# Slots of two new by eight old fields, and dense layers in two halves, in a kernel of pair interactions

**Trace summary.** The page is one execution under the profiler, slowest core; times in us unless marked ns, Lnnn a source line. Parts: engine busy times, 40 slices in busy tenths (PEclk is TensorE's granted clock), DMA queues, the critical chain, the costliest instruction groups (busy, mean ns, idle before and its releaser), DMA issues.

```text
span 836.7 us, 22861 instructions
## 1 busy us (share of the span) xinstructions
PE 776.1 (93%) x7372; PEld 513.0 (61%) x7372; DVE 735.4 (88%) x963; ACT 728.6 (87%) x5664; POOL 488.3 (58%) x527
## 2 busy tenths in 40 slices
PE   2498989999999999999999999999999999999995
PEld 1455646666566656666576665666566665667664
DVE  1399999898998999899998989989898999989882
ACT  0389998898989999798988989889998989989794
POOL 7877776565665666556565666656565565653000
PEclk9699999999999999999999999999999999999998
DMA  4671111111111111111111111111111111100000
GB/s 116 208 237 29 29 27 27 20 25 22 25 22 22 26 22 25 22 22 26 23 26 20 23 25 24 24 20 26 22 25 25 20 25 23 26 20 16 1 2 0
DMA packets 27129, 28.62 MB, mean 34 GB/s; under 512 B 13562, under 2 KB 14595, under 8 KB 27011
## 3 DMA queue, kind: packets, MB, share of 16 engines
q0 software_dynamic: 16384, 16.81, 10.3%
q1 hardware_dynamic: 10626, 10.37, 4.0%
HBM read 27.14 MB, written 0.01 MB: 32 GB/s over the span
## 4 chain that ended last, share of the span: by engine, by line
PE 52%; DVE 22%; ACT 11%; issue 10%; POOL 3%; DMA 1%; DVEq 1%; POOLq 0%
PE T L511 17%; PE T L500 13%; PE psE L460 11%; ACT prod L343 10%; PE psZ L524 8%; DVE prod_t L392 7%; DVE z L423 5%; DVE prod L410 5%; POOL E L285 3%; DVE prod L415 2%; DVE prod L412 2%; PE psE L445 1%; DVE prod L416 1%; PE T L460 1%; PE psE L455 1%
## 5 line engine op out<-in xcount | busy, mean ns | idle before, releaser
L343 ACT ACTIVATE prod<-prod 128x64 f32<-128x64 f32 x2752 | 658.1, 245 | 8.8 <-DVE prod L410 4.9
L285 POOL DMA_INDIRECT E<-tbl,idx x512 | 483.1, 944 | 277.6 <-DVE prod_t L392 80.0
L343 ACT ACTIVATION_READ_ACCUMULATOR prod<-prod 128x1 f32 x2752 | 526.2, 191 | 0.0
L511 PE MATMUL T<-kst,eT 64*128 64x512 f32 (+5 forms) x1920 | 330.4, 459 | 23.7 <-DVE prod L410 9.1
L392 DVE TENSOR_TENSOR prod_t<-T,eT 128x1024 f32<-128x1024 f32 x192 | 233.1, 1214 | 51.5 <-PE T L500 51.5
L410 DVE TENSOR_TENSOR prod<-T,E 128x1024 f32<-128x1024 f32 x192 | 230.4, 1213 | 14.9 <-PE T L511 14.6
L511 PEld LDWEIGHTS T<-kst,eT 64*128 64x128 f32 x1920 | 170.6, 188 | 101.4 <-issue 56.8
L500 PEld LDWEIGHTS T<-eT,kst 64*128 64x128 f32 x3072 | 192.1, 189 | 61.1 <-issue 37.4
L500 PE MATMUL T<-eT,kst 64*128 64x128 f32 x3072 | 223.3, 285 | 1.3 <-DVE prod_t L392 1.1
L423 DVE TENSOR_REDUCE z<-prod 128x7 f32<-128x448 f32 (+1 forms) x320 | 185.7, 580 | 0.0
L524 PE MATMUL psZ<-prod_t,ones 128*32 128x256 f32 x1536 | 102.8, 385 | 0.0
(11 more groups left out here) (29 smaller groups left out, 127.7 us busy)
## 6 DMA issues: line engine op xcount, KB each, us to landing
E<-tbl,idx POOLq DMA_INDIRECT x512, 2.4
kst<-K_T SPq DMA_DIRECT2D x28, 256.0 KB, 5.2
w<-W_top SPq DMA_DIRECT2D x1, 1280.0 KB
kst<-K_T SPq DMA_DIRECT2D x4, 192.0 KB, 5.1
w<-W_top SPq DMA_DIRECT2D x1, 512.0 KB
z<-dense_ctx SPq DMA_DIRECT2D x16, 8.0 KB
idx<-ids SPq DMA_DIRECT2D x1, 240.0 KB, 6.2
y_out_dram<-y SPq DMA_DIRECT2D x7, 1.0 KB
```

Of the source, the lines that this page charges most:

```text
L285: nc.gpsimd.indirect_dma_start(out=E[:, u, f, :], out_offset=None, in_=tables[f], in_offset=bass.IndirectOffsetOnAxis(ap=idx[:, t, f:f + 1 ...
L343: last = nc.scalar.activation(x, x, ACT.Copy, accum_out=z[:, t % 2, Z_AT[s] + m:Z_AT[s] + m + 1])
L511: last = nc.tensor.matmul(T[:, s_ring(t, s), x * BANK + m * D:x * BANK + (m + w) * D], eT[rows, t % 2, i // 2, :], kst[rows, at + m * D:at ...
```

**Starting point.**

| | us |
|---|---|
| median of three runs | 839.43 (838.61 to 839.77) |
| the profiled execution | 838.47 |
| its span | 836.65 |
| first tile, VectorE's first slot to its last | 18.39 to 79.22 |
| second tile | 79.22 to 124.85 |
| an even and an odd tile of the middle | 50.50 and 48.04 |
| last tile | 766.62 to 819.30 |

**Task.**

```python
e = jnp.stack([tbl_0[ids[:, 0]], ..., tbl_31[ids[:, 31]]], axis=1)
p = e[:, ROW_IDX]; q = e[:, COL_IDX]          # 496 pairs
z = jnp.einsum('bne,hne,bnh->bn', p, kernel, q)
h = jnp.concatenate([z, dense_ctx], axis=1)
h = jnp.maximum(h @ W_top1 + b_top1, 0.0)
h = jnp.maximum(h @ W_top2 + b_top2, 0.0)
y = h @ W_top3
```

**Modification.** Slots of groups 1 to 3 become two new fields by eight old ones throughout. A `cross` slot has the two new fields on the left (from eT) and the eight old ones on the right, and the old group may be 0, 1 or 2 for either kind. Slots are ordered by the stack they need, and `first` and `second` of a group come last. In the first tile the transposes go by single stacks, one slot ahead of the first slot that needs them, each waits for two gathers, and SyncE asks for K three stacks ahead (`K_LEAD`).

A unit of the first layer is cut into three and two blocks, one of the second into two and two (`SPLIT`); the first part is issued one slot earlier, after that slot's products and uses, and the bank is held over the slot between. The steps of the units move (`MLP_STEP`); the fourth first-layer unit goes into the next tile, for which zT is held twice. `SUM_LAG` becomes 5. Counts of instructions of a slot's kinds stay: 12 turned, 12 `cross`, 4 `first`, 4 `second`.

The diff's core:

```diff
-SUM_LAG = 3
+SUM_LAG = 5
...
 ORDER = ("first second",
-         "turned turned first turned second turned",
-         "cross turned first turned cross turned cross turned second cross",
-         "cross turned cross cross turned first cross cross turned cross cross turned second cross")
-TURNED_BLOCKS = {1: (0,), 2: (0,), 3: (0,)}
-CROSS_BLOCKS = {1: (), 2: (1,), 3: (1, 2)}
+         "turned0 cross0 turned0 turned0 first second",
+         "turned0 cross1 cross1 cross0 turned0 cross1 cross1 cross0 first second",
+         "cross0 turned1 cross2 turned0 cross1 turned2 cross0 turned1 turned2 cross0 turned1 turned2 first second")
 PAUSE_AFTER = 4
+SPLIT = {"l1": 3, "l2": 2}
+SPLIT_STEPS = 1
+DVE_SHARE = {16: 7, 12: 5}
+K_LEAD = 3
 TR_STEP = (-4, -1, 4, 15)
-TR_STEP_0 = (-1, 1, 4, 15)
-Z_STEP = 8
-MLP_STEP = {("l1", 0): (1, 11), ("l1", 1): (1, 18), ("l1", 2): (1, 21), ("l1", 3): (1, 25),
-            ("l2", 0): (2, 11), ("l2", 1): (2, 18), ("l3", 0): (2, 22)}
-BEFORE_LAST_STEP = MLP_STEP | {("l2", 0): (2, 1), ("l2", 1): (2, 6), ("l3", 0): (2, 11)}
+Z_STEP = 7
+MLP_STEP = {("l1", 0): (1, 12), ("l1", 1): (1, 18), ("l1", 2): (1, 23), ("l1", 3): (2, 2),
+            ("l2", 0): (2, 14), ("l2", 1): (2, 18), ("l3", 0): (2, 21)}
+BEFORE_LAST_STEP = MLP_STEP | {("l1", 3): (1, 29), ("l2", 0): (2, 1), ("l2", 1): (2, 6), ("l3", 0): (2, 11)}
...
+    UNITS = [[range(0, GS), *(range(x, x + 1) for x in range(GS, STACKS))]]
+    UNITS += [[range(GS * g, GS * g + GS) for g in range(GROUPS)]] * (TILES - 1)
...
+    for n, unit in enumerate(UNITS[0]):
+        g, a = unit[0] // GS, unit[0] % GS
+        uses.append((first_right[g] + g * a - 1, "tr", 0, n))
...
+        if use[0] in SPLIT:
+            assert uses[n - 1][0] <= at - SPLIT_STEPS
+            first_parts_at.setdefault(at - SPLIT_STEPS, []).append((n, *use))
...
-        zT = sb("zT", [P, KC, 2 * P], F32)
+        zT = sb("zT", [P, 2, KC, 2 * P], F32)
...
-            for s in range(first_right[1]):
+            for s in range(NS):
+                stack = GS * SLOTS[s][0][2] + SLOTS[s][0][3] - K_LEAD
+                if SLOTS[s][0][2] > 0 and (stack < 0 or SLOTS[s][0][2:] != SLOTS[s - 1][0][2:]):
+                    sp.wait_ge(gathered_0[max(0, stack)], 16 * 2)
                 load_k(s)
-            for g in range(1, GROUPS):
-                sp.wait_ge(gathered[0][g - 1], 16 * GF)
-                for s in range(first_right[g], last_right[g] + 1):
-                    load_k(s)
...
-                if kind in ("first", "second"):
-                    pe.wait_ge(bank_free, ordinal["tr", t, h] + 1)
+                if t == 0 or s == first_right[h]:
+                    pe.wait_ge(bank_free, ordinal["tr", t, unit_of(t, GS * h + a)] + 1)
...
+            def begin_dense(n, what, x, m):
+
+                pe.wait_ge(bank_free, n)
+                wait_inputs(what, x, m)
+                size = len(MLPS[x]) * P
+                dense_layer(what, x, m, size, psE[:, 0:size], slice(0, SPLIT[what]))
...
                 for n, *use in uses_at.get(at, []):
                     use_bank(n, *use)
+                for n, *use in first_parts_at.get(at, []):
+                    begin_dense(n, *use)
                 if at in burst_at:
                     sum_burst(*burst_at[at])
```

More of the change, by code:

```diff
@@ L193, in dlrm_tower @@
         idx_rest = sem("idx_rest")
+        gathered_0 = [sem(f"gathered_0_{x}") for x in range(STACKS)]
         gathered = [[sem(f"gathered{u}_{g}") for g in range(GROUPS)] for u in range(2)]
@@ L395, in multiply @@
                     return
-                if s == first_upright[h]:
-                    dve.wait_ge(gathered[u][h], 16 * GF * (t // 2 + 1))
+                if s == first_own[h]:
+                    if t == 0:
+                        for x in range(GS * h, GS * h + GS):
+                            dve.wait_ge(gathered_0[x], 16 * 2)
+                    else:
+                        dve.wait_ge(gathered[u][h], 16 * GF * ((t + 1) // 2))
                 before = upright_at[t, s] - SHARED_RING + 1
@@ L440, in _, with transpose_unit @@
         def _(pe):
-            def transpose_group(t, g):
-                pe.wait_ge(gathered[t % 2][g], 16 * GF * (t // 2 + 1))
-                for a in range(GS):
-                    f = GF * g + 2 * a
-                    last = nc.tensor.transpose(psE[:, a * P:(a + 1) * P], E[:, t % 2, f:f + 2, :].rearrange("p f h -> p (f h)"), ident[:, :])
+            def transpose_unit(t, n):
+                unit = UNITS[t][n]
+                if t > 0:
+                    pe.wait_ge(gathered[t % 2][n], 16 * GF * ((t + 1) // 2))
+                for at, x in enumerate(unit):
+                    f = 2 * x
+                    if t == 0:
+                        pe.wait_ge(gathered_0[x], 16 * 2)
+                    last = nc.tensor.transpose(psE[:, at * P:(at + 1) * P], E[:, t % 2, f:f + 2, :].rearrange("p f h -> p (f h)"), ident[:, :])
                 last.then_inc(bank_full, 1)
```

117 lines of the change are left out of this document (65 added, 52 removed).

**Outcome.** The kernel now needs 1.6% less time.

The changed kernel took 825.2 us (median of four runs, 824.4 to 827.3) beside 839.5 for the kernel before (838.6 to 839.8): ratio 0.9835, 95% interval 0.9815 to 0.9856. That is faster by 14.3 us, 1.65%, where the sum had 23.4. The profiled execution took 824.7 us with a span of 822.8.

The account below looks back on a forecast made before the run. VectorE's work was taken as a tile's floor (45.63 us), with some 7 us per middle pair spent waiting, chiefly for T from TensorE. 838.47 − 6 (first tile) − 19.2 (six pairs) + 1.8 (last two tiles) + 0.96 = 816 us, range 802 to 834.

Parts of the forecast that it names:

- Middle, the walk: Tiles 2 to 13, slot by slot: VectorE waits 3.4 us per pair in place of 6.7.
- Middle, the reason: Six middle pairs: cut and moved units and reordered slots save 3.2 us per pair, −19.2 in all (−10 to −27).
- The price of a cut: TensorE between two halves: 0 to 0.2 us per split, up to 1.2 per pair; 0.2 per pair taken.
- TensorE as the bound: Rival, middle pairs: TensorE's busy time can't shrink, a pair takes 96.9, 1.65 saved, 825 us in all; chance 0.15.
- First tile: Slot 5 reaches VectorE at about 28.7; 11.4 us earlier less 5.8 of waits: −6 us (−7 to −3).
- The ScalarE chain of waits: First tile: transposes evacuated behind ScalarE's reductions keep VectorE waiting before slots 10, 14, 18, 21 and 27, 5.8 us.
- The half microsecond set aside for K loads: First tile: K loads moving beside the gathers delay slot 5 by 0.5 us and nothing later.
- Tile 15: First halves stand behind the evacuation of the unit before; VectorE waits 9.2 us instead of 6.44; with tile 14 +1.8.
- Tail: After VectorE's last slot to the end: unchanged, 0 us.
- the rival at 855: Rival, slower: first halves wait for the bank psE, one reduction of 2.15 lost at three places per pair; chance 0.10.
- Full cover: Rival, middle pairs: the halves hide altogether, a pair takes 92.5, 799 us in all; chance 0.12.
- the first tile alone: Rival: moving units only moves waits to slots of bursts, the middle stays, 835 us in all; chance 0.08.

Follow-up runs that it names:

- the old order with the old lag: The kernel before with only its dense units cut into halves, the first half one slot earlier: 857.92 us, a pair of 100.84.
- whole units: The changed kernel with each dense unit in one piece, at the slot of its second half: 822.97 us, a pair of 95.53.
- the kernel with the old places: The changed kernel with uncut dense units at the steps the kernel before gave them: 818.46 us, second tile started at 74.04.
- the late unit: The changed kernel, halves kept, with the fourth first-layer unit at slot 12 of the odd tile instead of 2 and those behind it later: 827.65 us.
- the filled first tile: The changed kernel with matmuls nobody reads before the first transposes, before those of stacks 4 to 7 and in slots 18, 21, 27: 824.76 us.
- the one at 77.67: The changed kernel with uncut units at the steps of the kernel before and SUM_LAG 3 instead of 5: 831.25 us, a pair of 97.09.

**Why the prediction was right, and where it was off.**

The direction and the order of size were right: the middle tiles carry the gain (16.1 of 13.9, the rest together going the other way), through less waiting of VectorE for T, as the reading of the earlier trace rows had it. Step by step:

**Middle, the walk.** VectorE's idle time was to be 3.4 us per pair and is 3.85 (95.86 less 46.01 + 46.00). Its places were: 0.4 before slot 14 (0.70 in the trace), 0.5 before 25 (0.87), 0.2 and 1.5 before 2 and 3 of the odd tile (0.27 and 1.50), 0.65 before the odd tile (0.22) and 0.2 at its end (0.06 there, and 0.23 before its slot 19). A walk over starts and pitches of the earlier trace rows found the places and, for the largest, the size.

**Middle, the reason.** Right sum, partly the wrong parts. The walk credited the halves with hiding the units. They cost 0.33 per pair here, and 2.3 in the old order with the old lag. What gained was the order of slots (1.45) and the lag (1.20). Of the lag the forecast said that it "lets TensorE wait less for VectorE" and gave it no term of its own; it was near half of the gain.

**The price of a cut.** The forecast bounded it by 0 to 0.2 per split from the overlaps in the earlier trace rows, and took 0.2 for a whole pair. Measured: 0.27 per cut unit, 1.6 per pair of TensorE's time, above the upper bound of 1.2; 0.33 of it came out in the length of the pair, not far from the 0.2. The overlap of the last matmul of a group with the next group was the right kind of row, but a cut unit also puts its weight loads behind a change of shape twice: the groups of weight loads of first-layer units show 16.8 us idle before them with whole units and 30.3 with halves. That this is the cause is only argued from those two rows, and that idle time does not go with the matmuls' time throughout: the whole units of the kernel before have 24.3 us there and the same 67.9 us of matmuls. The cause of the 0.27 stays open.

**TensorE as the bound.** The rival at 825 was put aside because TensorE's busy time contains time of being held back. The busy time can indeed shrink and grow (93.85 with whole units, 96.24 in the kernel before with the longer lag), so it is no bound in itself. Yet with halves TensorE ends up idle for 0.61 us of a pair, and moving a unit only moves the waits. The rival's pair of 96.9 was a little too long, the forecast's 95.3 a little too short; the truth, 95.86, stands between, nearer to the forecast. That the total of 825 is the rival's is chance: its first tile and tile 15 were those of the forecast, and the misses there (4.3 and 2.6 us) made up the difference.

**First tile.** The mis-sized term. Slot 5 was to reach VectorE at 28.7 and came at 31.76, which is 3.1 of the 4.3 us that are missing. The step that failed is "TensorE still at the granted clock of 0.69 of this stretch": a mean over 22 us was carried over to single slots. The pitch of 2 us that it gave slots 2 to 4 is what the kernel with the old places shows with slots of 1.16, at 1.00 (22.43, 24.66, 26.52); in this execution each slot ran at 2.08 and they came 2.9 apart. Where the clock stayed up, the step came out as forecast (28.37), and the tile ended 5.2 us earlier than before, at 74.04, against the 6 of the forecast. The ScalarE chain of waits was sized well in sum: 5.8 us forecast from slot 10 on, 5.8 measured in six places, though slot 18 has 1.19 where 0.6 was forecast, 21 has 0.90 for 1.7, and 29 has 0.70 for nothing. The remaining 1.3 us lie behind slot 5: from there to the second tile it was 39.09 us before and is 45.80 now, 6.7 more, where 11.4 − 6 = 5.4 was booked. By the table by stretch VectorE's busy time is 0.5 us of that (38.70 to 39.19), its idle time 6.2. The half microsecond set aside for K loads beside the gathers was not needed where slot 5 came at 28.37: TensorE's waits there were ended by ScalarE or issue, none by a gather.

**Tile 15.** The sign was right, the size wrong (4.0 against 1.4), and so was the reason; at 56.69 us the tile is past the 56 that the forecast itself had named as a sign of being wrong. The walk's 9.2 us of VectorE's waiting came out (56.69 − 46.96 = 9.73, from 6.44), but of its added 2.8 only 1.4 had been put into the sum. The forecast let first halves stand behind the evacuation of the unit before. They do: TensorE's first halves at 777.01, 781.55 and 785.62 us wait 1.38, 0.89 and 0.34 us for ScalarE. That is 2.61 us in three places; but whole units stand there too, for 0.55, 1.22 and 0.74, 2.51 in all, in a tile 3.1 us shorter. What differs is how long TensorE's matmuls take. The groups of instructions of tile 15 alone, first whole units, then the kernel after:

```profile
L491 PE MATMUL psE<-zT,w 128*128 128x128 f32 x40 | 5.5, 285 | 2.5 <-ACT h1T L348 2.0 <-ACT eT L340 0.6
L491 PE MATMUL psE<-h1T,w 128*128 128x256 f32 x16 | 4.0, 392 | 0.0
```

```profile
L491 PE MATMUL psE<-zT,w 128*128 128x128 f32 x40 | 6.6, 295 | 2.6 <-ACT eT L340 1.4 <-ACT h1T L348 1.2
L491 PE MATMUL psE<-h1T,w 128*128 128x256 f32 x16 | 4.5, 405 | 0.0
```

Four first-layer units take 1.1 us more, two of the second layer 0.5, and the two of tile 14 another 0.5 (2.8 against 2.3): eight cuts, 2.1 us. The products of the slots between them take some 0.9 more as well (turned 13.8 against 13.5, upright ones of 256 to 512 columns the rest). Together these are the 3.0 us by which TensorE is busier than with whole units (54.08 against 51.12), and the tile is longer by that. With whole units the tile is only 0.9 longer than before (53.62 against 52.68), near the 1.4 of the forecast. The term that failed here is again the price of a cut: it was weighed for the middle pairs and given nothing in the last tile. What makes the products around the cuts longer stays open.

**Tail.** Forecast unchanged, measured 1.1 us shorter, but among kernels with the same last tile it differs too, so this is no effect of the change. It goes with the granted clock. From the end of VectorE's last multiplication on, after, then the late unit, then the filled first tile:

```profile
806.47:822.76 16.29, 10.23 (x79) 8.76 (x71) 0.92 (x3) 6.20 (x35) 0.00 (x0) 0.90 0.00 0
```

```profile
808.23:825.76 17.53, 11.48 (x79) 10.00 (x71) 0.92 (x3) 6.20 (x35) 0.00 (x0) 0.80 0.00 0
```

```profile
807.98:822.71 14.73, 8.68 (x79) 7.20 (x71) 0.92 (x2) 6.20 (x35) 0.00 (x0) 1.00 0.00 0
```

At 0.80, 0.90 and 1.00 the same 79 matmuls take TensorE 11.48, 10.23 and 8.68 us, and the tail shortens with them; the kernel before has 17.35 at 0.80.

**The other rivals.** The bank as a cause of slower middle tiles (the rival at 855) fell: TensorE's idle time in a middle pair is 0.61 us in all. Full cover (799) fell with the halves, and the first tile alone (835) with the 16.1 us of the pairs.

**What to carry over.**

When an order of work is changed together with the cutting of its long pieces, price the cut from both of its ends (here 0.27 us of TensorE for each, on the engine that had 0.6 us left) and try the order without it; the cheapest edit, two more slots of lag for the sums, was worth nearly half of what the middle tiles gained. Price an early, thinly filled stage by the row length at each level of the granted clock, not by a mean of the clock, and keep both results in the range. Where three engines are busy 90% and more, an edit on one place may only move its wait, as the late unit did: compare the sum of waits over a period, not the wait that was removed.

**What was not expected of the hardware.**

Executions of the same first-tile code started the second tile anywhere from 74.04 to 80.41 us. The runs show low stretches of the granted clock at different places: none from 21 to 48 us in the one at 74.04, at 23.6 to 33.8 in the one at 77.67. The start goes with them: over the first tile the column is 0.94 in the one at 74.04 and 0.88 in those at 77.67 and 77.63. The two others, after and whole units (80.41), have no clock events before 32.8 and 35.1 us and rows of 2.08 up to slot 5; later the one is low for 53.2 to 56.7 us, the other for 59.0 to 65.9. In the one at 77.67 TensorE's rows from 21 us up to the fall are much the same as in the one at 74.04 (a slot of 1.16 us, a transpose of 0.33, idle 0.46 and 0.83), so nothing in these rows tells why one fell and the other did not. What one edit of the first tile is worth can't be read within about 3 us from single runs.
